# Value products of four attention slots: two halves of sixteen matmuls for four quarters of eight

### Which function is being tuned?

```python
nx = _ln(x, ln1_g, ln1_b)
q = (nx @ wq + bq).reshape(b, s, H, HD).transpose(0, 2, 1, 3)
k = (nx @ wk + bk).reshape(b, s, H, HD).transpose(0, 2, 1, 3)
v = (nx @ wv + bv).reshape(b, s, H, HD).transpose(0, 2, 1, 3)
adjf = adj_matrix.astype(jnp.float32)
bias = jnp.where(adj_matrix > 0, 0.1 * edge_attr_matrix * adjf, -jnp.inf)[:, None]
scores = jnp.einsum('bhqd,bhkd->bhqk', q, k) / np.sqrt(HD) + bias
attn = jax.nn.softmax(scores, axis=-1)
out = jnp.einsum('bhqk,bhkd->bhqd', attn, v)
out = out.transpose(0, 2, 1, 3).reshape(b, s, d)
x1 = residual + (out @ wo + bo)
```

### What does the change do?

`attend` issues four key tiles (sixteen matmuls) at a call and not two (eight), and is called in every odd slot and not in every slot. For a unit this gives: before, quarters 0, 1, 2, 3 in the slots with s % 4 = 0, 1, 2, 3; after, half 0 with s % 4 = 1 and half 1 with s % 4 = 3. The waits and the signal stay at the first and the last part.

```diff
-                    def attend(u, quarter):
+                    def attend(u, half):
 
                         g = u % 2
-                        if quarter == 0:
+                        if half == 0:
                             plan.unit_clear(pe, ("pv", u))
                             plan.free_of(pe, ("t", 4 * u + 3, 0))
                             plan.free_of(pe, ("t", 4 * u + 3, 1))
-                        for k in range(quarter * TT // 4, (quarter + 1) * TT // 4):
+                        for k in range(half * TT // 2, (half + 1) * TT // 2):
                             for h in range(4):
                                 ins = pe.matmul(plan.room(("pv", u))[h * HD:(h + 1) * HD, 0:P],
                                                 vtok[:, k, (4 * g + h) * HD:(4 * g + h + 1) * HD],
                                                 pt[:, u % 2, h, k, :], start=(k == 0), stop=(k == TT - 1))
-                        if quarter == 3:
+                        if half == 1:
                             ins.then_inc(plan.full_sem(("pv", u)), 1)
...
-                        if 4 <= s < SLOTS + 4:
-                            attend(s // 4 - 1, s % 4)
+                        if 4 <= s < SLOTS + 4 and s % 2:
+                            attend(s // 4 - 1, s % 4 // 2)
```

### What did one profiled run look like?

The page is one execution under the profiler, slowest core; times in us unless marked ns, Lnnn a source line. Parts: engine busy times, 40 slices in busy tenths (PEclk is TensorE's granted clock), DMA queues, the critical chain, the costliest instruction groups (busy, mean ns, idle before and its releaser), DMA issues. The chain is left out here.

```text
span 2775.7 us, 57517 instructions
## 1 busy us (share of the span) xinstructions
PE 2502.0 (90%) x21760; PEld 1953.2 (70%) x21760; DVE 1786.3 (64%) x3946; ACT 1420.3 (51%) x2776; POOL 792.0 (29%) x716
## 2 busy tenths in 40 slices
PE   4999889998899997998989989899898998989988
PEld 3668756687566875667756687567876678666776
DVE  5786448864588545885568745587556874568644
ACT  3774238742377324772257722576326762267522
POOL 1321243213431134211433114331153311533014
PEclk9999989999899998999989999899999999999999
DMA  7212131122411224121141211413114121231213
GB/s 244 86 49 92 58 107 58 41 92 60 113 55 44 84 62 125 42 89 54 46 125 55 98 42 36 137 43 113 47 30 124 55 100 54 57 99 53 92 56 80
DMA packets 185509, 214.87 MB, mean 77 GB/s; under 512 B 14026, under 2 KB 151763, under 8 KB 182867
## 3 DMA queue, kind: packets, MB, share of 16 engines
q1 hardware_dynamic: 185170, 210.45, 24.5%
HBM read 150.62 MB, written 31.46 MB: 66 GB/s over the span
## 5 line engine op out<-in xcount | busy, mean ns | idle before, releaser
L1144 DVE CUSTOM_DVE_ANT_0 psum<-psum,bias 128x1024 f32<-128x1024 f32 x512 | 629.4, 1231 | 278.3 <-PE psum L1231 268.1
L1240 PE MATMUL psum<-ident,prob 128*128 128x128 f32 x4096 | 571.7, 284 | 10.6 <-DVE pt L1166 10.4
L1060 ACT ACTIVATE prob<-psum,negmax 128x1024 f32<-128x1024 f32 x512 | 572.0, 1117 | 13.7 <-DVE negmax L1144 13.7
L1240 PEld LDWEIGHTS psum<-ident,prob 128*128 128x128 f32 x4096 | 453.0, 143 | 117.2 <-issue 115.7
L1071 ACT ACTIVATE pt<-psum 128x512 f32<-128x512 f32 x640 | 369.4, 597 | 200.8 <-PE psum L1240 200.8
L1231 PE MATMUL psum<-late_or_stacks 96*128 96x512 f32 x1024 | 377.5, 453 | 87.8 <-ACT prob L1060 45.0
L376 POOL TENSOR_SCALAR bias<-adj_i 128x1024 f32<-128x1024 int32 x65 | 245.7, 3779 | 736.6 <-DVE negmax L1144 555.0
L1253 PE MATMUL psum<-pt,vtok 128*32 128x128 f32 x8192 | 328.2, 279 | 3.2 <-DVE pt L1166 3.1
L433 ACT ACTIVATE tmp<-psum,cols 128x256 f32<-128x256 f32 (+1 forms) x388 | 199.4, 528 | 246.7 <-PE psum L453 123.3
L1253 PEld LDWEIGHTS psum<-pt,vtok 128*32 128x32 f32 x8192 | 193.2, 109 | 179.1 <-issue 173.2
L1166 DVE COPY pt<-psum 128x512 f32<-128x512 f32 x384 | 264.7, 689 | 13.8 <-PE psum L1240 13.8
(11 more groups left out here) (144 smaller groups left out, 4870.3 us busy)
## 6 DMA issues: line engine op xcount, KB each, us to landing
late_or_stacks<-late_weights SPq DMA_DIRECT2D x16, 2560.0 KB, 12.0
adj_i<-in_adj SPq DMA_DIRECT2D x65, 512.0 KB, 4.0
adj_i<-in_adj_t SPq DMA_DIRECT2D x64, 512.0 KB, 4.1
late_or_stacks<-qk_parts SPq DMA_DIRECT2D x216, 128.0 KB, 2.4
late_or_stacks<-q_parts SPq DMA_DIRECT2D x195, 128.0 KB, 2.6
q_parts<-qk_parts SPq DMA_DIRECT2D x34, 512.0 KB, 4.1
xin<-in_x SPq DMA_DIRECT2D x9, 1024.0 KB, 5.2
out_y<-x SPq DMA_DIRECT2D x64, 128.0 KB, 1.7
```

The costliest lines, as they stand in the source:

```text
L1060: act.activation(prob[:, s % 2, :], plan.room(("s", s)), ACT.Exp, bias=negmax[:, s:s + 1], scale=-1.0, accum_out=rowsum[:, s:s + 1]).then_ ...
L1144: dve.tensor_tensor_reduce(plan.room(("s", s)), plan.room(("s", s)), bias[:, t % 2, :], -1.0, BIG, ALU.add, ALU.min, negmax[:, s:s + 1]).t ...
L1240: ins = pe.transpose(plan.room(("t", s, i))[:, k * P:(k + 1) * P], prob[:, s % 2, (4 * i + k) * P:(4 * i + k + 1) * P], ident[:, :])
```

### How fast was the old version?

| what | us |
|---|---|
| median of three runs | 2779.74 |
| span of the profiled execution | 2775.7 |
| TensorE matmul busy | 2502.0 |
| VectorE busy | 1786.3 |
| ScalarE busy | 1420.3 |
| value products (L1253), matmul busy | 328.2 |
| transposes of the probabilities (L1240), matmul busy | 571.7 |

### What happened to the run time?

Slower: a run takes 1.7% more time than it did.

| what | before | after |
|---|---|---|
| median, us | 2779.17 (4 runs) | 2829.38 (4 runs, 2827.26 to 2832.34) |
| ratio | 1 | 1.0173, 95% interval 1.0157 to 1.0188 |
| span of the profiled execution | 2775.7 | 2830.6 |

The change made the kernel 50.2 us slower by the medians (their quotient is 1.018, inside the interval of the ratio). First the page of the kernel after: its first lines, with busy time and share for each engine, and of its groups those of TensorE in the attention loop (busy, mean ns | idle before, releaser).

What follows compares the result with a forecast made beforehand. The attention loop's pace was taken to set the whole span. Third and fourth slots +0.37 us, first and second -0.17 us: net +0.20 us per group, times 128 is +25 us, about 2803 us; predicted 2802 us, range 2765 to 2830.

Steps and rivals of the forecast that it cites:

- two quarters of 0.57 us would become a block 0.40 us longer than one: Attention loop, TensorE: merging two quarters of value products saves a switch, 0.17 us each time, 0.34 us per four slots.
- the third slot gives back nothing: Third slot of a group: ScalarE's copy, exponential and next scores keep it near 2.05 us, from 2.08; -0.03 us.
- the fourth slot pays in full: Fourth slot: ScalarE's value-result copy and exponential wait for the last product, so next scores come 0.40 us later.
- the first slot of each group shrinks by 0.57 us: First slot, without its quarter: can shrink 0.57 us, its exponential being early; with the second's +0.40 us, -0.17 us.
- The strongest way to the other side: Attention loop: TensorE sets every slot, 0.34 us times 128 saved, 2736 us; faster by over 0.3% was given 0.25.

### Why the direction was right and the size was not

The kernel became 50.2 us slower, from 2779.2 to 2829.4 us; the prediction was 2802 us, with a range to 2830. Its direction was right, and it forecast less than half of what came. (Its own terms, 25 us on 2780, give 2805 and not 2803.) In what follows the first to the fourth slot of a group are those with s % 4 = 0 to 3. The main cause of the outcome: the products moved into slots in which their time lies on the path, 0.44 us in each second and fourth slot, and out of slots whose length was largely set by something else, so that no third slot of the steady loop and only some of the first slots gave anything back. The second half of the products, in the fourth slot, was forecast at +47 us; merged alone it made the kernel 2829.0 us, +49. The first half, in the second slot, was forecast at -22 us; merged alone it made it 2784.2 us, +4. That is where the prediction missed.

- That two quarters of 0.57 us would become a block 0.40 us longer than one, saving 0.17 us: nearly right. The block is 1.01 us, 0.44 longer, and saves 0.13.
- That the third slot gives back nothing, since the copy of the transposes before it, the exponential and the next scores are a chain that hangs on the slot's own start: the timeline agrees. The slot was 2.08 us with its quarter and 2.08 without, and from that copy to the next scores it took 1.91 us both times. A second chain, VectorE's copy and then the transposes, ends within 0.05 us of it, and which of the two would hold the slot alone wasn't tried.
- That the fourth slot pays in full, through ScalarE's copy of the value result and the exponential behind it: right in the amount, +0.44 us where +0.40 was forecast, and right in the cause for half of these slots. With the copy put behind the exponential the fourth slot without a projection (s % 8 = 3) fell from 3.24 to 2.52 us, and the kernel from 2829 to 2810 us. The fourth slot with the projection (s % 8 = 7), from which the prediction read its chain, stayed at 3.82 us by that edit. In the kernel before, in the slot that starts at 148.69, the exponential ends at 151.35, but the next scores start at 152.08, behind the projection, and TensorE works all the way. There the block costs TensorE's own time, and that the amount agreed was luck.
- That the first slot of each group shrinks by 0.57 us, "as its exponential is early": this is the step that failed. It looked for one releaser, ScalarE, and took the slot to be free when that one was. The first slots with s % 8 = 4, and slot 8, did shrink, 2.19 to 1.58 us. The others with s % 8 = 0 stayed at 2.37, since a transpose at their end waits for the PSUM area that VectorE's residual add frees, and the residual stands behind a score that starts 0.67 us into the slot. There are six of these in each sequence, 48 times 0.57 = 27 us. With the residual put ahead of that score the slot fell to 1.37 us and the kernel with halves from 2829 to 2782 us; the kernel with quarters went only from 2780 to 2769 us.

The ledger, for the stretch from the start of slot 4 to the start of slot 61 in all eight sequences, which is 49.7 us longer in the trace of the kernel after:

| slots | how many | forecast, us | measured, us |
|---|---|---|---|
| first, behind a projection (16 to 56) | 48 | -27 | 0 |
| first, the others | 72 | -41 | -45 |
| second | 112 | +45 | +49 |
| third | 112 | -3 | -3 |
| fourth | 112 | +45 | +49 |
| sum | 456 | +18 | +50 |

Of the 32 us between the sums the slots that gave nothing back are 27, and the longer blocks 9, less 4 since the other first slots gave more than 0.57 us on average. The last 4 are mostly slot 60, in which VectorE's layer norm work had held TensorE before: it fell by 1.00 us. The 3 us of the third slots are nearly all slot 42, where such work had held TensorE too; slots of the steady loop gave 0.00. The forecast has another +8 us for slots 61 to 67, which it counted like the others, though from slot 62 on no scores are computed in them. For these and everything else the medians leave under 1 us and the spans of the two profiled executions 5.

The strongest way to the other side, 2736 us with every slot set by TensorE, failed in the third slots, in the first slots behind a projection and in the fourth with s % 8 = 3: all of them are set by others.

Nor is a longer block a loss in itself: with the two halves in the first and third slot of a group the kernel took 2783.3 us, ratio 1.0006 (0.9995 to 1.0017), by blocks of the same 1.01 us. The fourth slots then won 0.6 us each, where no projection follows since the copy had nothing to wait for, and where one does since TensorE had less to do. With 0.2 us in each second slot this paid for the first and third.

The clock had no part in it. In a stretch of the attention loop the granted clock is 1.00 of 2.4 GHz before and after. Columns: us, busy time of each engine with its instructions, granted clock, DMA share, GB/s; the kernel after:

```profile
120.00:160.00 40.00, 35.54 (x433) 26.89 (x432) 32.19 (x61) 29.95 (x60) 12.03 (x4) 1.00 0.16 48
```

TensorE's busy time in this stretch was 38.93 us before. The Trainium skill, page "Perfetto Trace Analysis", section "Matmul Optimizations", advises to execute matmuls back to back in batches, for the sake of the engine's power scaling. Here there was nothing to win by that: the clock was at its upper level already, in quarters as in halves, 0.966 on average over either run.

Both waits, that of the transpose for the residual add and that of the exponential for the copy of the value result, come of fixed order. VectorE's residual was ready to run in the first microsecond of its slot, since the projection had ended before the scores began, and it stood behind the score all the same. The Trainium skill, page "PSUM — Partial Sum Buffer", section "Engine vs sequencer instructions", calls the queues of ScalarE, VectorE and GpSimd strictly first in, first out. The traces agree: the residual at 157.79 us follows a score that began at 156.64, and moved ahead in the program it ran at 156.32, 0.20 us into the slot and not 1.82.

### What carries over to other kernels?

Work taken out of a slot of a pipelined loop comes back only if the slot's other chains are shorter than what is left, so write down all of them, with the engine's own program order and every shared PSUM area, and not just the one that releases it now; an engine that looks back to back may hide a wait just as long. Look at the rows of the weight loads too: in the kernel before they showed the wait for the residual add, 0.30 us in 48 slots, where the matmul rows showed none. Look at every kind of slot, here all eight and not one group of four; a slot that looks typical, like the fourth with a projection here, can be set by another chain than its twin. Place the larger block where its end releases nobody at once, and keep short work that frees a buffer ahead of long work that waits.

### What was not expected of the hardware?

The save from merging two blocks of value products was one switch, 0.13 us (2 times 0.57 against 1.01 us), though the records of L1253 lost 51.5 us of busy time, 0.20 us a merge: only part of what the records count stood in the way of the next instruction. What follows the scores matters too. In the slot behind a projection TensorE went from the start of the scores to the products in 0.56 us before (152.08 to 152.64), and without products to the transposes in 0.47 us after (155.97 to 156.44). In the other slots scores to products took 0.66 us (142.24 to 142.90 before), and without products scores to transposes 0.57 us (145.85 to 146.42 after).
